# Four layers on eight dense graphs, one core: upper transposes two chunks later in the first half, two chunks of the next graph at each graph's end, and the layer norm in six pieces

## The chip, the core and the metric

One core of one Trainium2 chip. Its engines run their own instruction streams and wait for each other on semaphores: TensorE (PE in the rows; PEld is its weight load), VectorE (DVE), ScalarE (ACT), GpSimd (POOL), and SyncE (SP), which here issues every DMA. The metric is device time in microseconds of one execution, as the median of several runs.

## The reference

x is 8 graphs of 2048 nodes with 64 values each, adj is 8 x 2048 x 2048 in float32. Four layers follow each other, each on a layer norm of x that is cut at zero. The change lies in the first of them alone:

```python
h = jnp.maximum(_layernorm(x, axis=-1), 0.0)
x = x + _L0_gnn_ref(h, adj, L0_gnn_U, L0_gnn_w_scale)

Ws = 0.5 * (W + jnp.swapaxes(W, -1, -2))      # W is adj
A = jax.nn.sigmoid(U @ U.T)                    # the same for every graph
K = Ws * A[None, :, :]
deg = jnp.maximum(K.sum(axis=-1), EPS)
d = jax.lax.rsqrt(deg)
K = K * d[:, :, None] * d[:, None, :]
return w_scale * jnp.einsum('bnm,bmc->bnc', K, x)
```

The other three (attention, a gated recurrent unit, and a normalised Laplacian with a batch norm over all graphs) make the second half of the program, which the change does not touch.

## The kernel before

**Tiles.** K is symmetric. Its 16 x 16 tiles of 128 x 128 are built for the lower half and the diagonal only, in 40 chunks a graph. A chunk is one row block n with up to four column blocks (512 columns; next to the diagonal 128, 256 or 384). `chunks` lists them in ten groups of four: for g = 0 to 3 and k = 0 to g, the rows 4g to 4g+3 at the columns 4k to 4k+3. The last group has its rows in falling order. The tiles above the diagonal are transposes of the finished ones: `uppers` has 36 entries a graph, one for each column block m and row group g, each of 8 transposes of 128 x 128 (a high and a low half of four tiles), or of 6, 4 or 2 in the groups on the diagonal.

**A chunk's way.** (1) PE, `k_step`: transposes adj's column tiles into PSUM (L467), then the product for the sigmoid's argument (L469). (2) ACT, `k_sig` (L775): the sigmoid. DVE, `k_sum` (L1117): adj plus its transpose. (3) DVE, `k_mul` (L1128): sum times sigmoid, with its row sums. (4) ACT, `k_hi` (L784): the float16 high half into `mat`. (5) POOL (L1007): the low half. (6) PE, `upper` (L486): waits until POOL has written the low halves of its group's last chunk, then transposes. (7) ACT, `k_up` (L792): copies that into `mat`, with its row sums. All buffers between these steps have two places, those of the transposed uppers three. So `k_step` of chunk ck waits for the sum and the sigmoid of ck-2, and `k_mul` of ck waits for POOL at ck-2.

**Order.** Each engine's order is written out by hand, chunk by chunk. `ups_at[ck]` says which uppers PE issues behind `k_step` of chunk ck: those of a group whose last chunk is c stand at c+2 to c+5, and the three of the last group stand behind all chunks. ACT takes at chunk ck: sigmoid of ck, the upper copies of ck-1, high half of ck-1. DVE takes: sum of ck, multiplication of ck-1. POOL takes the low halves in order.

**Beside it.** While graph b's K is built, PE multiplies graph b-1's K by its vectors (`y_block`, L500 and L502): 16 product blocks, block i behind `k_step` of the chunk that `Y_AT[i]` names; DVE and POOL add each four up (`y_post` L1139, `y_add` L995 and L999) at the chunks in `Y_POST`. Writing graph b's tiles over those of b-1 waits for the product blocks that read them. DVE also makes the layer norm of h at the chunks in `LN_AT`: `centred` of the first 8 row blocks at 17 and of the other 8 at 21 (six instructions each, L1043 to L1048), the reciprocal root at 27 (L64 to L69), the scaling at 30 (L1054).

**A graph's end.** When the last upper copy is through, DVE sums the row sums, takes the reciprocal root, and scales h (L1169 to L1175), ACT writes the vectors' high half (L808), DVE the low half (L1180), and only then can PE start the graph's products. Loads: SP brings adj in units of two chunks into four places; a place is free when DVE has summed both of its chunks.

Of the kernel before, what the change touches and what calls it, by code (L numbers as in the profile page):

```python
# [15 lines left out]
ALU = mybir.AluOpType  # L16
# [7 lines left out]
P = 128  # L24
# [47 lines left out]
def gnn_kernel(nc, x, adj, U, w_scale, L1W, L1a, W1, b1, W2, b2, W_ih, b_ih, W_hh, b_hh,  # L72
# [25 lines left out]
    with ctx:  # L98
# [175 lines left out]
        LN_AT = (17, 21, 27, 30)  # L274
# [153 lines left out]
        Y_AT = (0, 1, 2, 3, 4, 5, 6, 7, 9, 11, 13, 15, 18, 20, 22, 24)  # L428
        Y_POST = (4, 8, 16, 25)
# [6 lines left out]
        def _(pe):  # L436
# [17 lines left out]
            def k_step(b, ck, beside=None):  # L454
# [16 lines left out]
                if beside is not None:  # L471
                    beside(ck)
                for u in ups_at[ck]:
                    upper(b, u)

            def upper(b, u):

                m, g = uppers[u]
                pe.wait_ge(klo_done, b * NCH + min(CB * (g * (g + 1) // 2 + m // CB) + CB, NCH))
                if not (isinstance(b, int) and b == 0 and u < 3):  # L480
                    pe.wait_ge(kup_done, b * NUP + (u - 2))
                first = max(m + 1, CB * g)
                for n in range(first, CB * g + CB):
                    for part in range(2):
                        c = (n - first) * 2 + part
                        ins = pe.transpose(k_ps[u % 3][:, c * P:(c + 1) * P], mat[:, n, m, part, :], ident16[:, :])  # L486
                ins.then_inc(kup_t, 1)

            def y_block(b, i, part=None):
# [18 lines left out]
            for ck in range(NCH):  # L508
                k_step(0, ck)
            for u in ups_at[NCH]:  # L510
                upper(0, u)
            for b in range(1, B):
                def products(ck):
                    for i in range(NB):
                        if ck == Y_AT[i]:
                            y_block(b - 1, i)

                for ck in range(NCH):
                    k_step(b, ck, products)
                for u in ups_at[NCH]:  # L520
                    upper(b, u)
# [247 lines left out]
        def _(act):  # L769
# [26 lines left out]
            def k_batch(b):  # L796
                for ck in range(NCH + 2):
                    if ck < NCH:
# [4 lines left out]
                    if 1 <= ck <= NCH:  # L803
                        k_hi(b, ck - 1)
                for half in range(2):
# [230 lines left out]
        def _(dve):  # L1036
            def centred(ch, src, dst, blocks):

                s = slice(*blocks)
                wide = [P, blocks[1] - blocks[0], C]  # L1040
                src, sq, xc = src[:, s, :], dst[:, s, :], tmp[:, s, 0:C]
                mean, var = st[:, 0, s], st[:, 1, s]
                ch.link(dve.tensor_reduce(mean, src, AX, ALU.add))  # L1043
                ch.link(dve.tensor_scalar(mean, mean, -1.0 / C, None, ALU.mult))
                ch.link(dve.tensor_tensor(xc, src, mean.unsqueeze(2).to_broadcast(wide), ALU.add))
                ch.link(dve.tensor_tensor(sq, xc, xc, ALU.mult))
                ch.link(dve.tensor_reduce(var, sq, AX, ALU.add))
                ch.link(dve.tensor_scalar(var, var, 1.0 / C, LN_EPS, ALU.mult, ALU.add))  # L1048

# [92 lines left out]
            def k_batch(b, last):  # L1142

                ln = Chain(dve, ln0_step, b * (6 + LN_STEPS))
                for ck in range(NCH + 1):
                    if last is not None and ck in Y_POST:
                        y_post(last, Y_POST.index(ck))
                    if ck < NCH:
                        k_sum(b, ck)
                    if 1 <= ck <= NCH:  # L1150
                        k_mul(b, ck - 1)
                    if ck == LN_AT[0]:
                        dve.wait_ge(x0_in, b * 16 + 16)
# [9 lines left out]

                ch = Chain(dve, deg_step, b * DEG_STEPS)
# [17 lines left out]
                ins.then_inc(v0_done, 1)  # L1182
                assert ch.n == DEG_STEPS, ch.n
# [382 lines left out]
```

## Time and profile before

| | us |
|---|---|
| median of 3 runs | 2687.66 (2686.14 to 2689.59) |
| the profiled execution | 2691.4 |
| its span | 2689.6 |
| first half: K of graph 0, no products beside it | 28.7 to 141.5 |
| first half: K of graphs 1 to 7, products of 0 to 6 | 141.5 to 931.3 |
| the rest, from the products of graph 7 on | 931.3 to 2689.6 |

Times within the span are microseconds from its start. A row of the timeline gives start, duration, engine, line, operation, output and inputs, the number merged into it, and in brackets how long the engine sat idle before it and who ended that wait. A row of the windows gives each engine's busy time in a stretch; PEclk is the granted TensorE clock as a share of its upper level, 2.4 GHz (0.50 is 1.2 GHz).

### The profile page before, as it was taken

The numbers are of one execution on the slowest core, as the hardware profiler recorded it, in microseconds if no ns is written. First come the engines' busy times: TensorE is split into PE (matmuls) and PEld (weight loads), VectorE is DVE, ScalarE is ACT, GpSimd is POOL, SyncE is SP. The second block draws the span as 40 slices with busy tenths as digits, with TensorE's granted clock in tenths as the row PEclk, the third lists the DMA queues.
The fourth block names the chain that finished last, engine by engine and source line by source line (L and its number), as shares of the span: only waits on it lengthen the run. The fifth ranks groups of instructions, "written<-read, shape, count | busy, mean of one in ns | idle before, by whom it ended". The sixth has DMA issues, their size and how long they took to land. (4 is left out here: it accounts for less than half of the span.)

```text
span 2689.6 us, 64842 instructions
## 1 busy us (share of the span) xinstructions
PE 2229.0 (83%) x26865; PEld 1801.2 (67%) x26865; DVE 1884.0 (70%) x4276; ACT 1470.9 (55%) x2842; POOL 475.3 (18%) x472
## 2 busy tenths in 40 slices
PE   4676776757767577999999999999999999999978
PEld 3464554645545465768768768768768768768758
DVE  4665757657576566688688688688688688688554
ACT  3656666566675655447347347447347347348304
POOL 2443545435454300000000000000000000000010
PEclk7687888878788797989989989989989989989986
DMA  5555655656556460034034034034034034034015
GB/s 160 180 158 161 191 169 167 185 153 199 168 165 188 129 220 26 2 117 168 2 118 167 2 118 167 2 120 165 2 120 164 2 122 162 2 122 139 2 45 161
DMA packets 210070, 323.01 MB, mean 120 GB/s; under 512 B 63346, under 2 KB 137202, under 8 KB 209778
## 3 DMA queue, kind: packets, MB, share of 16 engines
q1 hardware_dynamic: 209778, 318.88, 37.8%
q8 instruction: 213, 3.49, 0.5%
q14 instruction: 79, 0.65, 0.1%
HBM read 301.99 MB, written 16.84 MB: 119 GB/s over the span
## 5 line engine op out<-in xcount | busy, mean ns | idle before, releaser
L547 PE MATMUL acc<-vec,mat 128*128 128x130 f16 x4096 | 438.9, 224 | 30.7 <-DVE vec L1371 23.3
L1007 POOL TENSOR_TENSOR mat<-scr,mat 128x512 f16<-128x512 f32 (+3 forms) x320 | 361.0, 1131 | 511.2 <-ACT mat L784 510.4
L549 PE MATMUL acc<-vec,mat 128*128 128x65 f16 x4096 | 425.5, 196 | 0.0
L547 PEld LDWEIGHTS acc<-vec,mat 128*128 128x128 f16 x4096 | 380.7, 100 | 35.3 <-DVE vec L1371 24.6
L549 PEld LDWEIGHTS acc<-vec,mat 128*128 128x128 f16 x4096 | 372.4, 100 | 5.8
L486 PE MATMUL acc<-ident,mat 128*128 128x128 f16 x1920 | 188.8, 253 | 222.4 <-POOL mat L1007 222.4
L622 PE MATMUL acc<-cat,scr 128*128 128x130 f16 x2048 | 354.5, 220 | 15.6 <-DVE scr L1298 15.6
L1117 DVE TENSOR_TENSOR scr<-rows,tp 128x512 f32<-128x512 f32 (+3 forms) x320 | 194.2, 607 | 233.7 <-PE tp L467 222.7
L622 PE MATMUL acc<-vec,scr 128*128 128x130 f16 x2048 | 354.0, 220 | 0.0
L622 PE MATMUL acc<-vec_d,cols 128*128 128x130 f16 x2048 | 353.9, 219 | 0.0
L858 ACT ACTIVATE scr<-cols,s2st 128x512 bf16<-128x512 f32 x512 | 328.7, 715 | 9.9 <-PE acc L622 8.3
L486 PEld LDWEIGHTS acc<-ident,mat 128*128 128x128 f16 x1920 | 137.3, 114 | 274.0 <-POOL mat L1007 242.4
L817 ACT ACTIVATE mat<-tp 128x512 f16<-128x512 f32 x365 | 216.3, 597 | 161.6 <-PE tp L531 160.9
L1192 DVE SCALAR_TENSOR_TENSOR mat<-tp,mat 128x512 f16<-128x512 f32 x365 | 248.4, 689 | 65.6 <-ACT mat L817 49.6
L775 ACT ACTIVATE scr<-acc 128x512 f32<-128x512 f32 (+3 forms) x320 | 169.6, 530 | 216.3 <-PE acc L469 214.4
L500 PE MATMUL acc<-vec,mat 128*128 128x128 f16 x2048 | 223.5, 232 | 55.6 <-DVE vec L1180 53.3
L1128 DVE SCALAR_TENSOR_TENSOR scr<-scr 128x512 f32<-128x512 f32 (+3 forms) x320 | 245.6, 767 | 25.5 <-POOL mat L1007 25.4
L792 ACT ACTIVATE mat<-acc 128x1024 f16<-128x1024 f16 (+3 forms) x288 | 253.5, 882 | 11.0 <-PE acc L486 11.0
L531 PE MATMUL tp<-ident,rows 128*128 128x128 f32 x1460 | 231.2, 282 | 30.0 <-DVE mat L1192 20.8
L500 PEld LDWEIGHTS acc<-vec,mat 128*128 128x128 f16 x2048 | 197.1, 106 | 81.7 <-DVE vec L1180 54.9
L784 ACT ACTIVATE mat<-scr 128x512 f16<-128x512 f32 (+3 forms) x320 | 182.7, 571 | 98.1 <-DVE scr L1128 97.6
L502 PE MATMUL acc<-vec,mat 128*128 128x64 f16 x2048 | 217.5, 203 | 0.0
(247 smaller groups left out, 4535.8 us busy)
## 6 DMA issues: line engine op xcount, KB each, us to landing
rows<-in_adj_dram SPq DMA_DIRECT2D x384, 512.0 KB, 4.7
cols<-in_adj_dram SPq DMA_DIRECT2D x96, 512.0 KB, 5.3
cols<-in_adj_dram SPq DMA_DIRECT2D x32, 384.0 KB, 4.5
rows<-in_adj_dram SPq DMA_DIRECT2D x32, 256.0 KB, 2.6
x_scratch<-xt SPq DMA_DIRECT2D x16, 512.0 KB, 3.4
v_scratch<-yred SPq DMA_DIRECT2D x8, 520.0 KB, 2.9
mat<-v_scratch SPq DMA_DIRECT2D x8, 520.0 KB, 6.1
cat<-in_x_dram SPq DMA_DIRECT2D x8, 512.0 KB, 4.3
```

Source lines behind the costliest of these rows:

```text
L486: ins = pe.transpose(k_ps[u % 3][:, c * P:(c + 1) * P], mat[:, n, m, part, :], ident16[:, :])
L500: pe.matmul(y_ps[:, o:o + P], mat[:, j, i, 0, :], vec[:, j, 0:2 * C], start=(j == 0), stop=False, skip_group_check=True)
L502: ins = pe.matmul(y_ps[:, o:o + C], mat[:, j, i, 1, :], vec[:, j, 0:C], start=False, stop=(j == NB - 1), skip_group_check=True)
L531: ins = pe.transpose(t_bank(c, wide)[:, j * P:(j + 1) * P], rows[:, i % 2, (CB * k + j) * P:(CB * k + j + 1) * P], ident[:, :])
L547: pe.matmul(a[:, o:o + 2 * D], mat[:, j, i, 0, :], vec[:, j, :], start=(j == 0), stop=False, skip_group_check=True)
L549: ins = pe.matmul(a[:, o:o + D], mat[:, j, i, 1, :], vec[:, j, 0:D], start=False, stop=(j == NB - 1), skip_group_check=True)
L622: ins = pe.matmul(a[:, s // 3, (s % 3) * 2 * D:(s % 3 + 1) * 2 * D], m[:, g % (2 * RING), i * P:(i + 1) * P], v[:, j, :], start=False, sto ...
L792: act.activation(mat[:, m, first:CB * g + CB, :, :], k_ps[u % 3][:, 0:(CB * g + CB - first) * 2 * P].rearrange("p (n s c) -> p n s c", s=2 ...
L858: act.activation(large_b[:, g % (2 * RING), :], s1row[:, q * 512:(q + 1) * 512], ACT.Relu, bias=s2st[:, j:j + 1], scale=STEEP).then_inc(po ...
L1007: pool.tensor_tensor(mat[:, n, m0:m1, 1, :], k_f32_b[:, ck % 2, 0:(m1 - m0) * P].rearrange("p (i c) -> p i c", c=P), mat[:, n, m0:m1, 0, : ...
L1128: dve.scalar_tensor_tensor(out=k_f32_b[:, ck % 2, 0:w], in0=a_sum_b[:, ck % 2, 0:w], scalar=0.5 * MAT_SCALE, in1=s_sig_b[:, ck % 2, 0:w], ...
L1192: dve.scalar_tensor_tensor(out=mat[:, CB * k:CB * k + CB, i, 1, :], in0=t_bank(c, wide).rearrange("p (j c) -> p j c", c=P), scalar=MAT_SCA ...
```

## The change

It moves instructions and adds none. The moves:

- Uppers stand at c+4 to c+7 behind their group's last chunk c, not c+2 to c+5, cut off at the end by hand: two at chunk 38, two at 39, four behind all chunks. The last group's three come in the order 14, 13, 12, and each waits only for the last chunk that it reads, not for the whole group.
- Chunks 0 and 1 of graph b+1 (`AHEAD = 2`) are begun at graph b's end: on PE and ACT between the last uppers, their sums on DVE ahead of the degree, the multiplication of chunk 0 between the scaling of h and the vectors' low half, that of chunk 1 behind it.
- The layer norm's two `centred` halves become `moved` and `spread`, three instructions each, at chunks 13, 16, 19 and 22; root and scaling stay at 27 and 30.
- `Y_AT` and `Y_POST` spread the product blocks to chunk 27; on ACT the high half of the last chunk comes ahead of the last four upper copies.

```diff
     uppers = [(m, g) for g in range(NQ) for k in range(g + 1) for m in range(CB * k, min(CB * k + CB, CB * g + CB - 1))]
+    uppers[1 - CB:] = uppers[:-CB:-1]
...
-        ups_at[min(CB * block + CB + 1 + m % CB, NCH if m // CB == NQ - 1 else NCH - 1)].append(u)
+        ups_at[min(CB * block + CB + 3 + m % CB, NCH - 1)].append(u)
+    ups_at[NCH - 1], ups_at[NCH] = [NUP - 6, NUP - 5], [NUP - 4, NUP - 3, NUP - 2, NUP - 1]
+    ups_at[NCH - 2] = [NUP - 8, NUP - 7]
...
-        LN_AT = (17, 21, 27, 30)
+        LN_AT = (13, 16, 19, 22, 27, 30)
+        AHEAD = 2
...
-        Y_AT = (0, 1, 2, 3, 4, 5, 6, 7, 9, 11, 13, 15, 18, 20, 22, 24)
-        Y_POST = (4, 8, 16, 25)
+        Y_AT = (0, 1, 2, 3, 5, 6, 8, 9, 11, 13, 15, 17, 20, 22, 25, 27)
+        Y_POST = (4, 10, 18, 28)
...
-                pe.wait_ge(klo_done, b * NCH + min(CB * (g * (g + 1) // 2 + m // CB) + CB, NCH))
+                if m // CB == NQ - 1:
+                    pe.wait_ge(klo_done, b * NCH + NCH - 1 - (m % CB))
+                else:
+                    pe.wait_ge(klo_done, b * NCH + CB * (g * (g + 1) // 2 + m // CB) + CB)
...
+            def k_graph(b):
                 for ck in range(NCH):
-                    k_step(b, ck, products)
-                for u in ups_at[NCH]:
+                    if b == 0 or ck >= AHEAD:
+                        k_step(b, ck)
+                    if b > 0:
+                        for i in range(NB):
+                            if ck == Y_AT[i]:
+                                y_block(b - 1, i)
+                    for u in ups_at[ck]:
+                        upper(b, u)
+                for t, u in enumerate(ups_at[NCH]):
+                    if b + 1 < B and 1 <= t <= AHEAD:
+                        k_step(b + 1, t - 1)
                     upper(b, u)
```

**PE, inside a graph.** Graph 0, from chunk 9 (L467 and L469 are `k_step`, L486 is `upper`; `rows` and `cols` hold adj's tiles, `mat` the finished K). Before:

```order
L467 MATMUL tp<-ident,cols 128x128
L467 MATMUL tp<-ident,rows 128x128
L469 MATMUL acc<-yred,vec_d 128x256
L486 MATMUL acc<-ident,mat 128x128 x8
L467 MATMUL tp<-ident,cols 128x128 x2
L467 MATMUL tp<-ident,rows 128x128
L469 MATMUL acc<-yred,vec_d 128x384
```

After (`k_step` is L472 and L474, `upper` is L489), from the same chunk:

```order
L472 MATMUL tp<-ident,cols 128x128
L472 MATMUL tp<-ident,rows 128x128
L474 MATMUL acc<-yred,vec_d 128x256
L489 MATMUL acc<-ident,mat 128x128 x2
L472 MATMUL tp<-ident,cols 128x128 x2
L472 MATMUL tp<-ident,rows 128x128
L474 MATMUL acc<-yred,vec_d 128x384
L472 MATMUL tp<-ident,cols 128x128 x3
L472 MATMUL tp<-ident,rows 128x128
L474 MATMUL acc<-yred,vec_d 128x512
L489 MATMUL acc<-ident,mat 128x128 x8
```

The group of chunks 4 to 7 is complete with chunk 7; its first eight transposes stood behind chunk 9 and now stand behind chunk 11.

**DVE, the first half of the layer norm** (L1043 to L1048; L1117 and L1128 are the sum and the multiplication of a chunk). Before:

```order
L1128 SCALAR_TENSOR_TENSOR scr,bn_sum<-scr 128x512
L1043 TENSOR_REDUCE st<-cat 128x8
L1044 TENSOR_SCALAR st<-st 128x8
L1045 TENSOR_TENSOR tmp<-cat,st 128x8x64
L1046 TENSOR_TENSOR cat<-tmp 128x8x64
L1047 TENSOR_REDUCE st<-cat 128x8
L1048 TENSOR_SCALAR st<-st 128x8
L1117 TENSOR_TENSOR scr<-rows,tp 128x512
```

After (sum and multiplication are L1135 and L1146):

```order
L1051 TENSOR_REDUCE st<-cat 128x8
L1052 TENSOR_SCALAR st<-st 128x8
L1053 TENSOR_TENSOR tmp<-cat,st 128x8x64
L1135 TENSOR_TENSOR scr<-rows,tp 128x512
L1146 SCALAR_TENSOR_TENSOR scr,bn_sum<-scr 128x512
...
L1059 TENSOR_TENSOR cat<-tmp 128x8x64
L1060 TENSOR_REDUCE st<-cat 128x8
L1061 TENSOR_SCALAR st<-st 128x8
L1135 TENSOR_TENSOR scr<-rows,tp 128x512
```

Six instructions between two chunks became three, three chunks, and three more.

**ACT, the end of a graph** (L775 is the sigmoid, L784 the high half, L792 an upper's copy, L808 the vectors). Before, from the sigmoid of chunk 39:

```order
L775 ACTIVATE scr<-acc 128x128
L792 ACTIVATE mat,bn_sum<-acc 128x1024
L784 ACTIVATE mat<-scr 128x2x128
L792 ACTIVATE mat,bn_sum<-acc 128x1024 x2
L784 ACTIVATE mat<-scr 128x128
L792 ACTIVATE mat,bn_sum<-acc 128x768
L792 ACTIVATE mat,bn_sum<-acc 128x512
L792 ACTIVATE mat,bn_sum<-acc 128x256
L808 ACTIVATE vec<-tmp 128x8x64 x2
```

After (sigmoid L782, high half L791, copy L799, vectors L818):

```order
L782 ACTIVATE scr<-acc 128x128
L799 ACTIVATE mat,bn_sum<-acc 128x1024 x2
L791 ACTIVATE mat<-scr 128x2x128
L799 ACTIVATE mat,bn_sum<-acc 128x1024 x2
L791 ACTIVATE mat<-scr 128x128
L799 ACTIVATE mat,bn_sum<-acc 128x1024
L782 ACTIVATE scr<-acc 128x128
L799 ACTIVATE mat,bn_sum<-acc 128x256
L782 ACTIVATE scr<-acc 128x256
L799 ACTIVATE mat,bn_sum<-acc 128x512
L799 ACTIVATE mat,bn_sum<-acc 128x768
L818 ACTIVATE vec<-tmp 128x8x64 x2
```

Two more full upper copies stand behind chunk 39's sigmoid than before, and the sigmoids of the next graph's first two chunks stand among the last copies.

## Rows read from the trace of the kernel before

**Rows 1.** Windows of the whole span: each engine's busy us (instructions), PEclk, DMA, GB/s

```profile
28.70:141.50 112.80, 72.86 (x418) 47.44 (x418) 72.84 (x164) 72.25 (x155) 45.13 (x40) 0.62 0.61 189
141.50:931.30 789.80, 545.25 (x6494) 421.80 (x6494) 510.59 (x1169) 500.58 (x1077) 361.75 (x336) 0.83 0.58 172
931.30:2689.60 1758.30, 1605.86 (x19916) 1327.68 (x19916) 1292.55 (x2916) 896.73 (x1609) 66.65 (x82) 0.92 0.28 94
```

**Rows 2.** Waits, 366.7 to 930 us: engine, line, releaser, us in total, times, longest

```profile
PE acc L486 <- POOL mat L1007: 137.1, 45, 7.8
...
PE acc L500 <- DVE vec L1180: 33.0, 5, 6.6
```

**Rows 3.** Windows of one graph's period (PE, PEld, DVE, ACT, POOL), graph 3

```profile
368.16:392.94 24.78, 23.45 (x357) 19.56 (x358) 13.14 (x32) 10.94 (x25) 10.98 (x13) 0.91 0.64 180
392.94:415.32 22.38, 17.98 (x228) 13.87 (x226) 17.34 (x35) 16.20 (x35) 13.08 (x12) 0.92 0.59 180
415.32:447.24 31.92, 19.70 (x217) 14.79 (x214) 24.09 (x53) 19.99 (x44) 14.86 (x14) 0.79 0.63 194
447.24:475.11 27.87, 16.56 (x135) 11.87 (x133) 12.94 (x33) 22.89 (x50) 12.63 (x11) 0.81 0.52 156
475.11:480.91 5.80, 0.00 (x1) 0.01 (x1) 5.17 (x19) 1.40 (x4) 0.00 (x0) 0.50 0.40 91
```

**Rows 4.** Timeline of PE: a chunk's start, its product block, the next upper

```profile
380.12 0.63 PE L467 MATMUL tp<-ident,cols 128*128 128x128 f32 x4
...
381.01 0.23 PE L500 MATMUL acc<-vec,mat 128*128 128x128 f16 x1
...
382.38 0.50 PE L486 MATMUL acc<-ident,mat 128*128 128x128 f16 x6
```

**Rows 5.** Timeline of ACT: one chunk with an upper copy, start to start

```profile
459.21 0.60 ACT L775 ACTIVATE scr<-acc 128x512 f32<-128x512 f32 x1
459.69 1.03 ACT L792 ACTIVATE mat<-acc 128x1024 f16<-128x1024 f16 x1
...
461.21 0.61 ACT L775 ACTIVATE scr<-acc 128x512 f32<-128x512 f32 x1
```

**Rows 6.** Timeline of DVE: second half of the norm, then the root, each to the next sum

```profile
419.07 0.68 DVE L1043 TENSOR_REDUCE st<-cat 128x8 f32<-128x512 f32 x1
...
422.82 0.56 DVE L1117 TENSOR_TENSOR scr<-rows,tp 128x384 f32<-128x384 f32 x1
...
435.37 1.12 DVE L64 TENSOR_SCALAR st<-st 128x16 int32<-128x16 int32 x1
...
440.29 0.69 DVE L1117 TENSOR_TENSOR scr<-rows,tp 128x512 f32<-128x512 f32 x1
```

**Rows 7.** Groups by form, 368.16 to 480.91, then two such multiplications in time

```profile
L1128 DVE SCALAR_TENSOR_TENSOR scr<-scr 128x512 f32<-128x512 f32 x28 | 24.1, 860 | 1.1 <-POOL mat L1007 1.1
...
386.42 1.32 DVE L1128 SCALAR_TENSOR_TENSOR scr<-scr 128x512 f32<-128x512 f32 x1
...
388.47 0.68 DVE L1128 SCALAR_TENSOR_TENSOR scr<-scr 128x512 f32<-128x512 f32 x1
```

**Rows 8.** Timeline of PE: the next graph's first product, behind the degree

```profile
480.91 0.29 PE L500 MATMUL acc<-vec,mat 128*128 128x128 f16 x1 [6.61 <-DVE vec L1180]
```

**Rows 9.** Windows of graph 0, cut at the same chunks, its last 5.80 us left out

```profile
28.75:52.30 23.55, 16.50 (x71) 9.24 (x72) 12.61 (x31) 11.46 (x27) 8.81 (x9) 0.50 0.93 305
52.30:75.05 22.75, 17.01 (x99) 11.24 (x98) 16.31 (x29) 15.10 (x32) 9.53 (x8) 0.65 0.52 156
75.05:106.80 31.75, 19.54 (x119) 12.92 (x118) 23.45 (x54) 20.77 (x45) 14.66 (x12) 0.66 0.64 195
106.80:135.70 28.90, 19.82 (x135) 14.01 (x133) 15.33 (x33) 23.51 (x50) 12.14 (x11) 0.68 0.52 151
```

**Rows 10.** Timeline of PE: graph 0's waits for POOL in its first two windows

```profile
40.29 0.82 PE L486 MATMUL acc<-ident,mat 128*128 128x128 f16 x6 [1.86 <-POOL mat L1007]
...
49.44 1.04 PE L486 MATMUL acc<-ident,mat 128*128 128x128 f16 x8 [3.24 <-POOL mat L1007]
```

More of the change, by code:

```diff
@@ L88, in gnn_kernel @@
         block = g * (g + 1) // 2 + m // CB
-        ups_at[min(CB * block + CB + 1 + m % CB, NCH if m // CB == NQ - 1 else NCH - 1)].append(u)
+        ups_at[min(CB * block + CB + 3 + m % CB, NCH - 1)].append(u)
+    ups_at[NCH - 1], ups_at[NCH] = [NUP - 6, NUP - 5], [NUP - 4, NUP - 3, NUP - 2, NUP - 1]
+    ups_at[NCH - 2] = [NUP - 8, NUP - 7]
+    assert sorted(u for ups in ups_at for u in ups) == list(range(NUP))
     TCH = NB * NQ
@@ L452, in _, with k_step @@
             pe.wait_ge(set_dve, SET_DVE)
-            def k_step(b, ck, beside=None):
+            def k_step(b, ck):
                 n, k = chunks[ck]
@@ L505, in y_block @@
                     ins.then_inc(y_done, 1)
-            for ck in range(NCH):
-                k_step(0, ck)
-            for u in ups_at[NCH]:
[L511 to L516, printed above, removed]
-                for ck in range(NCH):
-                    k_step(b, ck, products)
-                for u in ups_at[NCH]:
+            def k_graph(b):
+                for ck in range(NCH):
+                    if b == 0 or ck >= AHEAD:
[9 more added lines that the diff above has]
+                        k_step(b + 1, t - 1)
                     upper(b, u)
+            for b in range(B):
+                k_graph(b)
             def a_chunk(b, c, wide):
@@ L796, in k_batch @@
             def k_batch(b):
-                for ck in range(NCH + 2):
-                    if ck < NCH:
+                for ck in range(NCH + 1):
+                    if (b == 0 or ck >= AHEAD) and ck < NCH:
                         k_sig(b, ck)
@@ L802, in k_batch @@
                             k_up(b, u)
-                    if 1 <= ck <= NCH:
                         k_hi(b, ck - 1)
+                for t, u in enumerate(ups_at[NCH]):
+                    if b + 1 < B and 1 <= t <= AHEAD:
+                        k_sig(b + 1, t - 1)
+                    k_up(b, u)
                 for half in range(2):
@@ L1036, in _, with moved, spread @@
         def _(dve):
-            def centred(ch, src, dst, blocks):
+            def moved(ch, src, blocks):
                 s = slice(*blocks)
-                wide = [P, blocks[1] - blocks[0], C]
-                src, sq, xc = src[:, s, :], dst[:, s, :], tmp[:, s, 0:C]
-                mean, var = st[:, 0, s], st[:, 1, s]
+                src, xc, mean = src[:, s, :], tmp[:, s, 0:C], st[:, 0, s]
                 ch.link(dve.tensor_reduce(mean, src, AX, ALU.add))
                 ch.link(dve.tensor_scalar(mean, mean, -1.0 / C, None, ALU.mult))
-                ch.link(dve.tensor_tensor(xc, src, mean.unsqueeze(2).to_broadcast(wide), ALU.add))
+                ch.link(dve.tensor_tensor(xc, src, mean.unsqueeze(2).to_broadcast([P, blocks[1] - blocks[0], C]), ALU.add))
+            def spread(ch, dst, blocks):
+                s = slice(*blocks)
+                sq, xc, var = dst[:, s, :], tmp[:, s, 0:C], st[:, 1, s]
                 ch.link(dve.tensor_tensor(sq, xc, xc, ALU.mult))
@@ L1048, in centred @@
                 ch.link(dve.tensor_scalar(var, var, 1.0 / C, LN_EPS, ALU.mult, ALU.add))
+            def centred(ch, src, dst, blocks):
+                moved(ch, src, blocks)
+                spread(ch, dst, blocks)
             def scaled(dst, ready, blocks):
@@ L1147, in k_batch @@
                         y_post(last, Y_POST.index(ck))
-                    if ck < NCH:
+                    if (b == 0 or ck >= AHEAD) and ck < NCH:
                         k_sum(b, ck)
-                    if 1 <= ck <= NCH:
+                    if (b == 0 or ck > AHEAD) and ck >= 1:
                         k_mul(b, ck - 1)
@@ L1153, in k_batch @@
                         dve.wait_ge(x0_in, b * 16 + 16)
-                        centred(ln, h, h, (0, 8))
+                        moved(ln, h, (0, 8))
                     if ck == LN_AT[1]:
-                        centred(ln, h, h, (8, NB))
+                        spread(ln, h, (0, 8))
                     if ck == LN_AT[2]:
+                        moved(ln, h, (8, NB))
+                    if ck == LN_AT[3]:
+                        spread(ln, h, (8, NB))
+                    if ck == LN_AT[4]:
                         rsqrt(ln, dve, rstd, var, tn)
-                    if ck == LN_AT[3]:
+                    if ck == LN_AT[5]:
                         scaled(h, h0_ready, (0, 8))
@@ L1162, in k_batch @@
                 assert ln.n == 6 + LN_STEPS, ln.n
+                if b + 1 < B:
+                    for ck in range(AHEAD):
+                        k_sum(b + 1, ck)
                 ch = Chain(dve, deg_step, b * DEG_STEPS)
@@ L1182, in k_batch @@
                 ins.then_inc(v0_done, 1)
+                if b + 1 < B:
+                    for ck in range(1, AHEAD):
+                        k_mul(b + 1, ck)
                 assert ch.n == DEG_STEPS, ch.n
```

7 lines of the change are left out of this document (3 added, 4 removed).

## The prediction

> **What bounds the kernel now.** I read the windows of the whole span first [rows 1]: seven equal periods take 789.80 us, 112.8 each, graph 0 takes 112.80, and the change touches nothing behind 931.3. So the question is what a period costs. In it no engine is full: of 112.8 us PE is busy some 78, DVE 73, ACT 71.5, POOL 52 (each column of the second row by seven). The table of waits says where PE's 35 idle us go [rows 2]: over five periods 137.1 us in uppers that wait for POOL, so 27.4 a period in nine waits, and 33.0 before the first product, 6.6 a period. The timeline shows the pattern: the first upper of each group waits, the others of the group do not; the longest such wait is 7.8 us [rows 2]. The wait is a latency, not POOL's load. An upper stands two chunks behind the last chunk that it reads, and that chunk's way (sum, multiplication, high half behind an upper copy on ACT, low half on POOL) is longer. While PE stands in its queue at the upper, it starts no further `k_step`, and the other engines run dry in turn.
>
> I cut a period at the same chunks everywhere: stage A from the first product block to chunk 11's `k_step`, B to chunk 20's, C to chunk 31's, D to the last upper copy, E the degree chain: 24.78, 22.38, 31.92, 27.87 and 5.80, sum 112.75 [rows 3].
>
> **Part by part.** The new floor of a stage is the busiest engine's work in it, since with the uppers two chunks later nothing waits at the head of PE's queue for something that is only just under way.
>
> Does the later place suffice? A chunk with a full upper costs ACT 2.00 us, the slowest pace without products [rows 5], and a chunk with a product costs PE 0.89 + 1.37 = 2.26 without an upper [rows 4]. Two chunks more are thus at least 4.0 us of lead. Of 27.4 us in nine waits the longest is 7.8 [rows 2], so the other eight have 2.45 on the mean. The longest holds the reciprocal root, which keeps DVE from 435.37 to 440.29 [rows 6], and there DVE's own work sets the pace (stage C). I price what is left of the waits at nothing in A, and at 0.5 us in C and in D.
>
> Stage A. Wait 1.33 (24.78 less PE's 23.45 busy); the rest is PE end to end. It leaves: chunk 1's `k_step` 0.9, one of nine product blocks 1.4 (blocks 0 to 8 stood before chunk 11, now 0 to 7), two full uppers 0.9 (start to start some 0.46). 23.45 - 3.2 = 20.2.
>
> Stage B. The work on PE is the same 17.98, with four product blocks as before. DVE has 17.34 with one half of the layer norm. An undisturbed half takes 3.75 [rows 6]; now three of four pieces stand here, so half a half more than the whole one before, up to 1.9 by itself; I take 0.9, since the whole half of before had run beside POOL and POOL's share of it may fall away when it is cut: 18.2. Two engines at 18 with buffers two deep do not mesh perfectly; I add 1.8. B = 20.0.
>
> Stage C. DVE has 24.09: a half norm (3.75), the root (4.92), the chunks. One of two pieces leaves (1.9), and the scaling (1.3) comes in, which fell just behind the cut before: 23.5. PE's 19.7 and ACT's 20.0 fit beneath. With 0.5 left over, C = 24.0.
>
> Stage D. ACT is busy 22.89 of 27.87, and the whole of that remains; the two sigmoids of the next graph add 0.6. The two extra copies behind chunk 39 are the same copies, only later. With 0.5, D = 24.0.
>
> Stage E. The two chunks ahead do not fill this gap: PE issues them between the last uppers and is idle afterwards as before, 6.6 us [rows 8], and ACT's backlog lets PE run dry a little sooner. Their worth is in A. The multiplication of chunk 0 stands in the chain, 0.3. E = 6.1.
>
> Together 20.2 + 20.0 + 24.0 + 24.0 + 6.1 = 94.3, against 112.75: 18.45 less, times seven 129.
>
> Graph 0 [rows 9] has no products. A: its two waits go, 1.86 and 3.24 [rows 10], 23.55 - 5.1 = 18.45, as its start hangs on the first loads. B: DVE 16.31 + 0.9 = 17.2, plus 1.3. C: DVE 23.45 - 1.9 + 1.3 + 0.5 = 23.4. D: ACT 23.51 + 0.6 + 0.5 = 24.6. E 6.1. Sum 91.1 against 112.75: 21.7 less.
>
> 129.2 + 21.7 = 150.9. Made against the profiled execution, 2691.4 - 150.9 = 2540.5; the median of the runs stands 3.7 below it, so 2537.
>
> What else moves: SP's loads. A place comes free when DVE has summed its two chunks, so loads keep the kernel's pace. The core takes 172 GB/s in a period [rows 1], at 94.3 us it would be 206, and graph 0's start shows 305 [rows 9]. In D, where a chunk will need 0.5 MB in 2.0 us at first, 250 is wanted; three units of lead cover the rest. I price the loads at nothing; were they late, it is a wait of PE for DMA in stage C or D. The product blocks spread to chunk 27 are read before the tiles are written over: the uppers of rows 12 to 15 begin at chunk 31. The clock: PE runs at 1.2 GHz behind its long waits (four transposes in `k_step` take 0.63 at the upper level [rows 4]; graph 0 had 0.50 to 0.68 granted [rows 9]). Fewer waits should raise the granted clock, which I count nowhere, as PE sets only stage A, where it is 0.91 already.
>
> **Rivals.** (1) *DVE and POOL get in each other's way.* The same multiplication takes 0.68 or 1.32, mean 0.86 [rows 7]; the long ones overlap a low half on POOL, as in the row at 386.42. The Trainium skill, SBUF — State Buffer, "Who interferes with whom", has the rule: a DVE instruction with two SBUF inputs and a GpSimd one that reads SBUF share an interface, and the second to issue blocks until the first is done; the trace agrees, since 1.32 is close to twice 0.68. POOL's 52 us in 94 instead of 113 make overlaps likelier, and the rule speaks against the change. If all of the sixteen wide multiplications in B and C take the long form, they cost 16 x (1.32 - 0.86) = 7.4 us a period; with a fifth on top for the layer norm's own instructions of two inputs, 9 us. Then a period is 103, and the kernel 2537 + 8 x 9 = 2609. For it: these stages are DVE's. Against it: the multiplication then mostly waits for POOL's earlier low half, so they do not start together.
>
> (2) *More than the forecast.* If B to D lose their reserve (1.8 + 0.5 + 0.5) and the same sixteen multiplications take their short form, 16 x (0.86 - 0.68) = 2.9, a period is 88.6, and the kernel 2537 - 8 x 5.7 = 2491.
>
> (3) *Slower.* The waits are not latency but pace: if each low half came later by as much as the uppers were moved, because ACT's queue puts two more copies ahead of it at each turn, then PE waits its 27.4 as before, and only the costs remain: two more full copies behind chunk 39's sigmoid on ACT, 1.0 each [rows 5], and 0.3 in E. 8 x 2.3 = 18, and 2688 + 18 = 2706. It decides once less than 2.3 of the 27.4 us a period goes. Against it: ACT's copies are one a chunk at either place.
>
> (4) *It doesn't do it:* within 0.2%, if PE waits for DVE's sums where it waited for POOL, and DVE is held by ACT. ACT and DVE are busy less than two thirds of a period, which speaks against it.
>
> **How the numbers follow.** The forecast, 2500 to 2575, gets 0.70; what lies between it and rival 1 (2575 to 2612) 0.16; what lies between it and rival 2 (2480 to 2500) 0.08; slower 0.03, no change 0.03. The range 2490 to 2600 takes in most of the first two neighbours and leaves out under 2 in 10. A difference of 0.2% (5.4 us) is about what a measurement of this kernel can tell from none. Faster 0.94, same 0.03, slower 0.03.
>
> **What would show it.** Right: the period near 94; waits of L489 for POOL under 3 us a period, from 27.4; ACT without gaps over a microsecond in D; the wait before the first product still 6 to 8 us; DVE over 75% busy, the granted clock over 0.9 in graph 1 to 7. Rival 1: the wide multiplication's mean over 1.1 us. Wrong: new waits of `k_step` for DVE or ACT that add to more than 15 us a period, or for DMA at all; D longer than 26 us.

## The result and the profile after

The changed kernel takes 2597.6 us (median of 4 runs, 2596.62 to 2600.42) against 2688.6 before (4 runs, 2686.14 to 2691.54): 0.9663 of it, 95% interval 0.9646 to 0.9680. That is 91 us less. The forecast was 2537, or 151 less. The measured time lies 2.4 us inside the upper end of the range, 2600, and in the band from 2575 to 2612 that had 0.16 of the chance. The profiled execution took 2600.4 us, its span is 2598.6. All stage figures below are of graph 3 of a profiled execution.

The windows of the whole span, as [rows 1]: graph 0, the seven periods with products, the rest.

```profile
28.75:126.45 97.70, 71.61 (x421) 44.10 (x421) 73.35 (x168) 70.84 (x156) 45.69 (x40) 0.78 0.71 218
126.45:839.80 713.35, 561.93 (x6498) 423.92 (x6499) 531.38 (x1166) 490.64 (x1076) 377.09 (x336) 0.82 0.63 190
839.80:2598.60 1758.80, 1604.72 (x19912) 1328.21 (x19910) 1292.00 (x2915) 896.79 (x1609) 66.74 (x82) 0.92 0.29 94
```

A period is 101.9 us, not 112.8 and not the 94.3 of the sum; graph 0 takes 97.7, not 112.8 and not 91.1. The rest is as long as it was. DVE's busy time has grown: 531.4 / 7 = 75.9 us a period, from 73.

The groups by line in the same seven periods (busy us and mean ns, then the idle time before them and who ended it), answering to [rows 2]:

```profile
L504 PE MATMUL acc<-vec,mat 128*128 128x128 f16 x1796 | 189.0, 231 | 57.7 <-DVE vec L1207 57.0 <-DVE yq L1157 0.7
L791 ACT ACTIVATE mat<-scr 128x512 f16<-128x512 f32 (+2 forms) x280 | 163.1, 583 | 161.0 <-DVE scr L1146 134.5 <-PE acc L506 25.5
L489 PE MATMUL acc<-ident,mat 128*128 128x128 f16 x1680 | 162.2, 247 | 29.0 <-ACT mat L799 28.3
L472 PE MATMUL tp<-ident,cols 128*128 128x128 f32 x839 | 158.3, 310 | 71.4 <-DVE scr L1135 51.9 <-ACT scr L782 12.8 <-issue 6.7
```

PE no longer stands idle before the uppers (L489) for POOL: the 29.0 us, 4.1 a period, are waits for ACT to empty the PSUM places, where the kernel before had 27.4 us a period for POOL alone. Their weight loads still wait for POOL, 44.1 us in 68 waits of at most 1.4 us, beneath PE's other work. One wait is new: `k_step` (L472) for DVE's sum, 51.9 us or 7.4 a period. Another has grown: ACT's high half (L791) waits for DVE's multiplication 134.5 us, or 19 a period, where the kernel before had 86.0 us in its seven periods, or 12. The gap before the first product (L504) is 57.0 us in eight waits, 7.1 each.

The windows of one period, cut at the chunks of [rows 3]:

```profile
330.65:352.12 21.47, 21.10 (x307) 17.90 (x307) 11.60 (x26) 8.91 (x19) 9.58 (x10) 0.87 0.64 183
352.12:371.75 19.63, 17.07 (x226) 13.10 (x226) 18.13 (x34) 15.38 (x36) 12.33 (x12) 0.97 0.60 186
371.75:398.24 26.49, 20.22 (x247) 15.05 (x246) 23.70 (x52) 19.53 (x43) 14.84 (x14) 0.89 0.75 234
398.24:426.90 28.66, 22.89 (x152) 15.35 (x152) 16.86 (x38) 25.04 (x58) 17.14 (x15) 0.62 0.60 184
426.90:432.75 5.85, 0.00 (x0) 0.00 (x1) 5.28 (x21) 1.26 (x3) 0.00 (x0) 0.50 0.39 90
```

| stage | before | sum of the forecast | after |
|---|---|---|---|
| A | 24.78 | 20.2 | 21.47 |
| B | 22.38 | 20.0 | 19.63 |
| C | 31.92 | 24.0 | 26.49 |
| D | 27.87 | 24.0 | 28.66 |
| E | 5.80 | 6.1 | 5.85 |

Stages A, B and E are within 1.3 us. C is 2.5 over. D did not shrink at all. Where the time at the end of C (which ends at 398.24) and in D goes is seen in the timelines of ACT and of DVE:

```profile
396.98 0.63 ACT L791 ACTIVATE mat<-scr 128x512 f16<-128x512 f32 x1 [3.20 <-DVE scr L1146]
...
401.06 0.63 ACT L791 ACTIVATE mat<-scr 128x512 f16<-128x512 f32 x1 [1.02 <-DVE scr L1146]
...
404.78 0.63 ACT L791 ACTIVATE mat<-scr 128x512 f16<-128x512 f32 x1 [2.60 <-DVE scr L1146]
405.32 0.58 ACT L782 ACTIVATE scr<-acc 128x512 f32<-128x512 f32 x1
```

```profile
390.81 1.12 DVE L64 TENSOR_SCALAR st<-st 128x16 int32<-128x16 int32 x1
...
395.05 0.69 DVE L1157 TENSOR_REDUCE yq<-acc 128x256 f32<-128x512 f32 x1
...
399.50 1.52 DVE L1146 SCALAR_TENSOR_TENSOR scr<-scr 128x512 f32<-128x512 f32 x1 [0.33 <-POOL mat L1017]
...
400.95 2.22 DVE L1072 SCALAR_TENSOR_TENSOR cat<-tmp,st 128x512 f32<-128x512 f32 x2
```

The root runs from 390.81 to 395.05, the sum of the last products follows, and at 400.95 the scaling takes 2.22 us (two of 0.68 would be 1.3). ACT stands idle for 3.20 us at the end of C, and for 1.02 and 2.60 us in D, meanwhile. From 405.32 on it has no gap:

```profile
405.32:426.90 21.58, 16.44 (x122) 11.37 (x121) 10.37 (x28) 21.58 (x50) 11.27 (x10) 0.66 0.65 196
```

So ACT, which sets the pace of the last 21.6 us, starved just ahead of them.

### The profile page after: what moved, and what is told of

It reads as the page before. It is cut to its first block and busy times, and to the rows that moved or that the text cites. A ratio compares the mean times of both kernels' runs of the same rounds, so it can differ in the third digit from the quotient of the medians.

```text
span 2598.6 us, 64835 instructions
## 1 busy us (share of the span) xinstructions
PE 2243.3 (86%) x26865; PEld 1800.6 (69%) x26865; DVE 1904.7 (73%) x4276; ACT 1459.5 (56%) x2842; POOL 491.3 (19%) x472
## 5 line engine op out<-in xcount | busy, mean ns | idle before, releaser
L554 PE MATMUL acc<-vec,mat 128*128 128x130 f16 x4096 | 439.5, 225 | 30.6 <-DVE vec L1401 23.3
L1017 POOL TENSOR_TENSOR mat<-scr,mat 128x512 f16<-128x512 f32 (+3 forms) x320 | 370.1, 1162 | 403.6 <-ACT mat L791 403.6
L1146 DVE SCALAR_TENSOR_TENSOR scr<-scr 128x512 f32<-128x512 f32 (+3 forms) x320 | 244.0, 762 | 58.8 <-POOL mat L1017 57.5
L791 ACT ACTIVATE mat<-scr 128x512 f16<-128x512 f32 (+3 forms) x320 | 186.4, 583 | 177.8 <-DVE scr L1146 151.0
L1135 DVE TENSOR_TENSOR scr<-rows,tp 128x512 f32<-128x512 f32 (+3 forms) x320 | 193.9, 606 | 109.0 <-issue 52.5
L504 PE MATMUL acc<-vec,mat 128*128 128x128 f16 x2048 | 220.1, 230 | 59.9 <-DVE vec L1207 57.0
L472 PE MATMUL tp<-ident,cols 128*128 128x128 f32 x960 | 188.0, 318 | 86.2 <-DVE scr L1135 58.8
L799 ACT ACTIVATE mat<-acc 128x1024 f16<-128x1024 f16 (+3 forms) x288 | 261.8, 923 | 0.0
L504 PEld LDWEIGHTS acc<-vec,mat 128*128 128x128 f16 x2048 | 195.1, 105 | 81.2 <-DVE vec L1207 58.9
L1029 POOL TENSOR_TENSOR yred<-cat 128x1024 f32<-128x1024 f32 x8 | 19.2, 2404 | 1086.2 <-DVE cat L1072 1086.2
L489 PE MATMUL acc<-ident,mat 128*128 128x128 f16 x1920 | 188.7, 249 | 33.0 <-ACT mat L799 31.8
L629 PEld LDWEIGHTS acc<-cat,scr 128*128 128x128 f16 x2048 | 199.4, 97 | 24.5 <-DVE scr L1328 20.3
```

The costliest lines, as they stand in the source:

```text
L504: pe.matmul(y_ps[:, o:o + P], mat[:, j, i, 0, :], vec[:, j, 0:2 * C], start=(j == 0), stop=False, skip_group_check=True)
L554: pe.matmul(a[:, o:o + 2 * D], mat[:, j, i, 0, :], vec[:, j, :], start=(j == 0), stop=False, skip_group_check=True)
L629: ins = pe.matmul(a[:, s // 3, (s % 3) * 2 * D:(s % 3 + 1) * 2 * D], m[:, g % (2 * RING), i * P:(i + 1) * P], v[:, j, :], start=False, sto ...
L799: act.activation(mat[:, m, first:CB * g + CB, :, :], k_ps[u % 3][:, 0:(CB * g + CB - first) * 2 * P].rearrange("p (n s c) -> p n s c", s=2 ...
L1017: pool.tensor_tensor(mat[:, n, m0:m1, 1, :], k_f32_b[:, ck % 2, 0:(m1 - m0) * P].rearrange("p (i c) -> p i c", c=P), mat[:, n, m0:m1, 0, : ...
L1135: dve.tensor_tensor(a_sum_b[:, ck % 2, 0:w], strip[:, (ck // 2) % SLOTS, n % 2, 0:w], tp[:, ck % 2, 0:w], ALU.add).then_inc(asum_done, 1)
```

## The experiments

Each experiment's time stands beside runs of the kernel before on the same chip. The changed kernel is the base of all but the last.

**The parts, one by one.** Uppers alone: nothing of the next graph ahead, products and norm where they were.

```diff
-        LN_AT = (13, 16, 19, 22, 27, 30)
-        AHEAD = 2
+        LN_AT = (17, 17, 21, 21, 27, 30)
+        AHEAD = 0
...
-        Y_AT = (0, 1, 2, 3, 5, 6, 8, 9, 11, 13, 15, 17, 20, 22, 25, 27)
-        Y_POST = (4, 10, 18, 28)
+        Y_AT = (0, 1, 2, 3, 4, 5, 6, 7, 9, 11, 13, 15, 18, 20, 22, 24)
+        Y_POST = (4, 8, 16, 25)
...
-                if b + 1 < B:
+                if b + 1 < B and AHEAD:
                     k_mul(b + 1, 0)
```

> Only the uppers stand later (and ACT's order of the last copies with them); no chunk of the next graph is begun early, the product blocks stand where they stood before, and the layer norm is again in two halves, at chunks 17 and 21. If the waits for POOL were what cost (my forecast's mechanism), this one part brings two thirds or more of the 91 us: 2610 to 2635. If the parts only work together, it brings less than half: above 2645.

It took 2597.5 us, 0.9668 of before (0.9640 to 0.9696): the whole of the change's gain, and faster than the first branch's 2610 to 2635. PE stands idle for POOL nowhere in its seven periods.

The other way round, the uppers back and all else kept:

```diff
-        ups_at[min(CB * block + CB + 3 + m % CB, NCH - 1)].append(u)
-    ups_at[NCH - 1], ups_at[NCH] = [NUP - 6, NUP - 5], [NUP - 4, NUP - 3, NUP - 2, NUP - 1]
-    ups_at[NCH - 2] = [NUP - 8, NUP - 7]
+        ups_at[min(CB * block + CB + 1 + m % CB, NCH - 1)].append(u)
+    ups_at[NCH - 1], ups_at[NCH] = [NUP - 5, NUP - 4], [NUP - 3, NUP - 2, NUP - 1]
```

> The changed kernel with the uppers back at two to five chunks behind their group, everything else kept (the last group's own order and waits too). Uppers alone brought all of the 91 us (2597.5), so without them little should be left: if the rest is worth nothing by itself, 2680 to 2692; if the rest is worth something that the uppers' part also reaches (pieces of the norm shorten the waits for POOL), 2655 to 2680.

2677.7 us, 0.9967 (0.9949 to 0.9986): 9 us (4 to 14) are all that the other parts bring by themselves. In its seven periods PE waits for POOL 165.4 us, where the kernel before had 191.5 in as many waits:

```profile
PE acc L488 <- POOL mat L1016: 165.4, 63, 7.0
```

The three other parts, taken out singly (`AHEAD = 0`; `LN_AT = (17, 17, 21, 21, 27, 30)`; `Y_AT` and `Y_POST` of before):

> The changed kernel without the next graph's two chunks at a graph's end. By my sum they are worth one k_step on PE at the start of a period and nothing at its end: 0.9 to 1.6 us in each of seven periods, so 2604 to 2609. If they fill the gap behind the last copies, they are worth more: above 2620.

> The changed kernel with the layer norm's halves whole again, at chunks 17 and 21. If DVE's long pieces starve ACT, the two cost some 2 us each more than four short ones, 3 to 5 us a period: 2620 to 2640. If buffers two deep cover a half as well as a piece, the time stays within 8 us of 2598.

> The changed kernel with the product blocks and their sums at the chunks of before. The last sum then stands at 25, not between root and scaling at 28, but blocks stand where PE is busiest. If the run of DVE's pieces at 27 to 30 costs, 1 to 2 us a period come back: 2582 to 2592. If PE's spread products are worth more, 2600 to 2610.

They took 2602.2 (0.9686, 0.9654 to 0.9718), 2608.3 (0.9708, 0.9675 to 0.9742) and 2602.8 us (0.9682, 0.9649 to 0.9716), against the change's 0.9663. Each interval overlaps the change's own, so a worth of 5, 11 and 5 us is an indication and no more. The first lies just below its expected 2604 to 2609. The second lies between its branches, over 2606 and under 2620. The third lies within 2600 to 2610: the products' place was not worth moving back.

**The place of DVE's long pieces.** The root in four pieces (2, 3, 3 and 3 instructions) and the scaling in halves, moved behind the place where ACT fills up:

```diff
+            ROOT_AT, ROOT_CUT, SCALE_AT = (31, 32, 33, 34), (2, 5, 8, 11), (36, 37)
...
-                    if ck == LN_AT[4]:
-                        rsqrt(ln, dve, rstd, var, tn)
-                    if ck == LN_AT[5]:
+                    if ck in ROOT_AT:
+                        t = ROOT_AT.index(ck)
+                        for step in roots_of(ln)[((0,) + ROOT_CUT)[t]:ROOT_CUT[t]]:
+                            step()
+                    if ck == SCALE_AT[0]:
                         scaled(h, h0_ready, (0, 8))
+                    if ck == SCALE_AT[1]:
                         scaled(h, h0_ready, (8, NB))
```

> The changed kernel with the layer norm's root in four pieces at chunks 31 to 34 and its scaling at 36 and 37, in the stretch in which ACT is busy without a gap and DVE half of it. Theory A (the forecast missed since the root, the sum of the products and the scaling on DVE at chunks 27 to 30 leave ACT idle for some 7 us just ahead of the stretch that ACT's own work fills): 4 to 6 us a period come back, 2550 to 2568. Theory B (DVE and POOL in each other's way everywhere): at most 1 us a period, 2590 or more.

2577.9 us, 0.9595 (0.9555 to 0.9636): some 18 us less than the change (0.9663 - 0.9595 = 0.0068 of 2689), a little over 2 a period. It lies between the branches: stage C gained 3.2 us, but D, in which ACT's gaps should have gone, grew by 1.0.

```profile
363.80:387.08 23.28, 18.88 (x245) 14.10 (x246) 20.36 (x43) 19.52 (x43) 14.98 (x14) 1.00 0.85 264
387.08:416.71 29.63, 20.16 (x152) 13.14 (x152) 21.58 (x47) 25.60 (x58) 15.58 (x15) 0.76 0.62 181
```

C fell to 23.3, but D is 29.6, with chunks 2.46 us apart instead of 2.00. One such round, from the timelines of POOL, DVE and ACT:

```profile
394.81 1.16 POOL L1017 TENSOR_TENSOR mat<-scr,mat 128x512 f16<-128x512 f32 x1 [1.29 <-ACT mat L791]
```

```profile
395.21 1.30 DVE L1146 SCALAR_TENSOR_TENSOR scr<-scr 128x512 f32<-128x512 f32 x1
```

```profile
396.56 0.63 ACT L791 ACTIVATE mat<-scr 128x512 f16<-128x512 f32 x1 [0.34 <-DVE scr L1146]
```

POOL's low half is under way when the multiplication of the next chunk starts, and that takes 1.30 instead of 0.68; its end at 396.51 is POOL's end, 395.97, and 0.54 more. Only then can ACT take the high half, and POOL the next low half at 397.27. Multiplication, high half and low half of successive chunks run in turn, though no semaphore says so. That was rival 1's mechanism, and the runs with POOL only writing, below, test it.

The whole norm where PE's products set the pace: `LN_AT = (3, 5, 7, 9, ...)`, the root in pieces at 12, 13, 15 and 17, the scaling at 20 and 21.

> The changed kernel with the whole layer norm in the stretch in which PE's products set the pace: its four pieces at chunks 3, 5, 7 and 9, the root in four at 12, 13, 15 and 17, the scaling at 20 and 21. DVE was busy 11.6 of 21.5 us there. If the place of DVE's work is what the forecast missed, stage C falls to 21 and stage D to 23 to 25 us, and the kernel to 2535 to 2560, below the 2578 of the root moved to the end. If contention with POOL sets the pace wherever the norm stands, 2575 to 2595.

2599.6 us, 0.9670 (0.9638 to 0.9703): no gain, and slower than either branch had it. Stages C and D did fall, from 55.2 to 48.6 together, and A and B rose by as much:

```profile
327.05:352.01 24.96, 21.36 (x307) 17.69 (x307) 17.43 (x35) 8.80 (x19) 9.69 (x10) 0.90 0.56 159
352.01:374.69 22.68, 19.23 (x225) 14.63 (x226) 19.71 (x42) 15.43 (x36) 12.57 (x12) 0.85 0.66 192
374.69:396.22 21.53, 19.85 (x245) 15.21 (x246) 18.25 (x39) 19.19 (x41) 14.18 (x13) 0.92 0.84 251
396.22:423.33 27.11, 20.66 (x152) 13.81 (x152) 14.51 (x34) 25.02 (x58) 15.98 (x15) 0.75 0.65 196
```

DVE is busy 17.4 of 25.0 us in A and still the stage is 3.5 longer. So DVE's idle time elsewhere in the stage did not pay for the pieces of the norm there. The norm's subtraction and square take 1.44 and 1.17 us in this stage; whether that, or the two places between the engines, costs the time, this run does not separate.

**POOL's reads.** POOL writes zeros as the low half and reads nothing from SBUF:

```diff
-                    pool.tensor_tensor(mat[:, n, m0:m1, 1, :],
-                                       k_f32_b[:, ck % 2, 0:(m1 - m0) * P].rearrange("p (i c) -> p i c", c=P),
-                                       mat[:, n, m0:m1, 0, :], ALU.subtract).then_inc(klo_done, 1)
+                    pool.memset(mat[:, n, m0:m1, 1, :], 0.0).then_inc(klo_done, 1)
```

> The changed kernel with POOL writing zeros as the low half (the tiles' low parts are left out of the computation), so that it reads nothing from SBUF. If DVE's multiplication and POOL's low half block each other, so that multiplication, high half and low half run in turn, this alone gives 5 us or more a period: the wide multiplication's mean falls from 0.88 to 0.70 and the kernel is below 2560. If they only share a bound elsewhere (ACT in stage D, DVE's pieces), under 2 us a period: above 2580. A shorter instruction on POOL is part of the gain in either case.

2513.8 us, 0.9351 (0.9319 to 0.9382), 84 us below the change: the first branch, with 10 us a period where it asked for 5. That run has two causes in it, since the write takes 0.53 us and the low half 1.16. The second one keeps POOL's step long: the same write twice, the second waiting for the first.

> As the run in which POOL only writes zeros as the low half (the tiles' low parts are left out of the computation), but it writes them twice, the second time behind the first, so that a chunk's step on POOL is again some 1.15 us long and still reads nothing. That run's 84 us were from two things at once. If POOL's read of SBUF holds up DVE, nearly all stays: 2515 to 2535. If the shorter step on POOL was what helped, nearly all is lost: 2575 or more.

2514.8 us, 0.9349 (0.9322 to 0.9376). The length of POOL's step is worth nothing that can be told; its read is worth all of the 84 us. The groups by form in seven periods of this run (L1147 is the multiplication, L1054, L1060 and L1073 the norm's subtraction, square and scaling):

```profile
L1147 DVE SCALAR_TENSOR_TENSOR scr<-scr 128x512 f32<-128x512 f32 x196 | 134.9, 688 | 22.6 <-POOL mat L1020 21.7 <-ACT scr L783 0.4 <-DVE scr L1136 0.2
...
L1054 DVE TENSOR_TENSOR tmp<-cat,st 128x512 f32<-128x512 f32 x14 | 9.7, 693 | 0.5
L1060 DVE TENSOR_TENSOR cat<-tmp 128x512 f32<-128x512 f32 x14 | 9.6, 686 | 0.0
...
L1073 DVE SCALAR_TENSOR_TENSOR cat<-tmp,st 128x512 f32<-128x512 f32 x14 | 9.0, 683 | 0.0
```

The same operations in the changed kernel, and POOL's low half:

```profile
L1017 POOL TENSOR_TENSOR mat<-scr,mat 128x512 f16<-128x512 f32 x196 | 267.6, 1373 | 152.5 <-ACT mat L791 152.5
L1146 DVE SCALAR_TENSOR_TENSOR scr<-scr 128x512 f32<-128x512 f32 x196 | 174.1, 888 | 28.3 <-POOL mat L1017 27.9
...
L1053 DVE TENSOR_TENSOR tmp<-cat,st 128x512 f32<-128x512 f32 x14 | 22.4, 1600 | 0.5
...
L1059 DVE TENSOR_TENSOR cat<-tmp 128x512 f32<-128x512 f32 x14 | 17.9, 1275 | 0.0
L1072 DVE SCALAR_TENSOR_TENSOR cat<-tmp,st 128x512 f32<-128x512 f32 x14 | 15.5, 1147 | 0.0
```

Each of these DVE operations has two inputs in SBUF and runs beside POOL's low halves, and each is longer in the changed kernel, the norm's more than the multiplication. The scaling of h at a graph's end has two as well, but POOL is idle there, and it takes 0.684 in both kernels. The sums, which read one input from PSUM, take 0.69 in both. And the stages with POOL only writing:

```profile
299.38:319.61 20.23, 20.23 (x306) 17.11 (x306) 10.01 (x26) 9.61 (x21) 8.70 (x20) 0.90 0.70 191
319.61:336.49 16.88, 16.49 (x227) 12.73 (x226) 14.24 (x34) 14.52 (x32) 8.86 (x18) 1.00 0.72 216
336.49:358.94 22.45, 18.61 (x246) 14.02 (x246) 19.15 (x52) 19.51 (x43) 12.01 (x24) 0.98 0.87 279
358.94:385.47 26.53, 20.80 (x152) 13.95 (x152) 14.53 (x38) 25.02 (x58) 14.04 (x27) 0.69 0.67 199
```

DVE's root, sum and scaling stand where they stand in the change, but C and D are 49.0 us together instead of 55.2, and ACT's three gaps there are 1.16, 1.17 and 0.34 us instead of 3.20, 1.02 and 2.60. They were mostly a product of the blocking, not of the order.

**A version that keeps the result.** The sigmoid goes back into its PSUM bank, so that the multiplication reads one input from SBUF:

```diff
+                if not known(b, ck - 1):
+                    pe.wait_ge(kf_done, b * NCH + (ck - 1))
                 pe.matmul(s_ps[:, ck % 2, 0:(m1 - m0) * P], u_st[:, n * P:(n + 1) * P],
...
-                if not known(b, ck - 1):
-                    act.wait_ge(kf_done, b * NCH + (ck - 1))
-                act.activation(s_sig_b[:, ck % 2, 0:w], s_ps[:, ck % 2, 0:w], ACT.Sigmoid,
+                act.activation(s_ps[:, ck % 2, 0:w], s_ps[:, ck % 2, 0:w], ACT.Sigmoid,
...
-                                         scalar=0.5 * MAT_SCALE, in1=s_sig_b[:, ck % 2, 0:w], op0=ALU.mult,
+                                         scalar=0.5 * MAT_SCALE, in1=s_ps[:, ck % 2, 0:w], op0=ALU.mult,
```

> The changed kernel, with the sigmoid written back into its PSUM bank, so that DVE's multiplication reads one input from SBUF and one from PSUM; POOL computes its low half as ever, and PE's next product into that bank waits for the multiplication, not for the sigmoid. If two SBUF inputs on DVE against POOL's reads are the trouble, the wide multiplication's mean falls from 0.88 to 0.70 and POOL's from 1.37 to 1.16, and half to most of the 84 us comes, 2530 to 2560; what stays is the layer norm's share and the later start of PE's product. If the pace is set elsewhere, 2590 to 2605.

2566.8 us, 0.9542 (0.9506 to 0.9578). The durations are as expected:

```profile
L1017 POOL TENSOR_TENSOR mat<-scr,mat 128x512 f16<-128x512 f32 x196 | 227.1, 1159 | 178.7 <-ACT mat L791 178.7
...
L1146 DVE SCALAR_TENSOR_TENSOR scr<-scr,acc 128x512 f32<-128x512 f32 x196 | 133.3, 680 | 6.7 <-POOL mat L1017 6.3 <-DVE scr L1135 0.4
```

The time is just outside the 2530 to 2560: some 31 to 33 us of the 84. The norm's subtraction, square and scaling still take 1.15, 0.77 and 1.18, and the table of waits has PE's product for the sigmoid waiting for the multiplication, 76.9 us between 126 and 800 us, which I take for the price of the shared bank:

```profile
PE acc L476 <- DVE scr L1146: 76.9, 97, 3.9
```

With the root and scaling late as well:

> Sigmoid in PSUM and the layer norm's root and scaling at chunks 31 to 37 together. With the multiplication no longer held up by POOL, the later pieces of the norm fit beneath ACT's work in stage D, which they did not before (0.5 us a chunk for five chunks there): 15 to 35 us below the run with the sigmoid in PSUM alone, 2505 to 2535. If they still interfere, within 8 us of it.

2544.9 us, 0.9460 (0.9433 to 0.9488), the best kernel here that computes the whole of it, 145 us below before and some 54 below the change. The late root and scaling are worth 22 us here, within the 15 to 35 expected, though 2505 to 2535 was missed, which had counted on a faster base. They are worth 18 us without the PSUM sigmoid; the two cannot be told apart, so that the pieces fit better without the blocking is not shown.

**The fourth corner.** The kernel before, with POOL writing twice:

> The kernel before, with POOL writing zeros twice in place of the low half (the tiles' low parts are left out of the computation), as in the run with the changed kernel that came to 2514.8. It gives the fourth corner: what the change is worth where POOL never holds up DVE. If the before had the hindrance hidden beneath PE's waits for POOL, it gains little there, 10 to 35 us, so 2655 to 2680, and the change is worth 140 to 165 without the hindrance, as the forecast's sum had it. If the hindrance cost the kernel before as much as the changed one, it comes to 2600 to 2615 and the change is worth some 91 either way.

2626.3 us, 0.9776 (0.9704 to 0.9848). Between the branches: the blocking cost the kernel before some 60 us (the interval allows 41 to 80), the changed one 84. Without it the change is worth 2626.3 - 2514.8 = 111 us (115 by the ratios, with both intervals 94 to 135). That is more than 91 by little more than the noise, and less than the 140 to 165 of the first branch. PE's waits for POOL are there without the blocking too:

```profile
PE acc L487 <- POOL mat L1010: 150.3, 63, 5.5
```

## Why the prediction was right and where it was not

**The bottleneck and its removal: right.** PE's 27.4 us a period of waiting for POOL were a latency at the head of its queue. Two chunks' distance removes them, in the changed kernel and in the run with the uppers alone, which has all of the gain; and they are no product of the blocking, since the kernel before keeps 150 us of its 191 with POOL only writing. Rival 3 (slower) and rival 4 (no change) fell with that.

**The next graph's two chunks: right.** The gap before the first product is 7.1 us (forecast: 6 to 8), and the run without them shows no worth beyond the one `k_step`, with the noise as large as that. **The loads: right.** The periods take 190 GB/s, and no wait for a DMA stands in their table of waits.

**The size: 91 us, not 151.** The step that failed is the one that opened "Part by part": the new floor of a stage is the busiest engine's work in it, with 0.5 us for all else in C and in D. Three things are in the missing 60, and they overlap.

*Stage D, 28.7 for 24.0, and stage C, 26.5 for 24.0*, hold 7.2 of the 7.8 us by which graph 3 is over. ACT's own work in D was under-counted: 25.0, not 22.9 + 0.6, as two upper copies, a high half and a sigmoid that fell ahead of the cut before now trail into it. The rest of D is idle time of ACT, 1.02 and 2.60 us around the scaling, where the sum had 0.5. In C DVE is busy 23.7 us, as summed, but idle for 2.8 and not 0.5, and behind the root ACT has its gap of 3.20 us. I had seen the root there, priced it as DVE's work in C, and not asked what ACT has to do meanwhile.

*The blocking of DVE and POOL.* It was rival 1, with the right mechanism, a price of 9 us a period and 0.16 of the chance for the ground between. Its 2609 stands nearer to the measured time than my 2537, but in part by luck. The runs give 84 us for the blocking in the changed kernel, 10 a period. But of that some 60 were already in the kernel before, inside the durations and waits that I read, so the 84 are not the miss; the change adds 24 to it (with the interval of the last run, 4 to 43). The sign that I named was the wrong one: the wide multiplication's mean is 0.89, not over 1.1. What grew is the norm's operations (the subtraction from 1.15 to 1.60, the scaling from 0.69 to 1.15), POOL's low half a little (from 1.31 to 1.37), and waits between them. The norm's subtraction, square and scaling in the seven periods of the kernel before:

```profile
L1045 DVE TENSOR_TENSOR tmp<-cat,st 128x512 f32<-128x512 f32 x14 | 16.0, 1146 | 0.5
...
L1046 DVE TENSOR_TENSOR cat<-tmp 128x512 f32<-128x512 f32 x14 | 12.5, 892 | 0.5
...
L1054 DVE SCALAR_TENSOR_TENSOR cat<-tmp,st 128x512 f32<-128x512 f32 x14 | 9.0, 686 | 0.0
```

The half norm of 3.75 us was not undisturbed either, as I had called it: by their means its six instructions are busy 3.2 us where POOL only writes. The run with POOL writing long has a period of (759.4 - 115.3) / 7 = 92.0 us against the 94.3 of the forecast. So the total of the sum is reached only where the blocking is gone, and there it agrees in part by luck: stage B takes 16.9 us for 20.0, and stage D 26.5 for 24.0.

*Stage A, 21.5 for 20.2.* The first two product blocks stand behind each other now and both run while PE's clock is at 1.2 GHz (0.50 granted) after the gap: 330.65 to 335.76 for two, 2.55 each, where the kernel before had 2.55 and 1.8 with a `k_step` between them.

**The clock: wrong.** I expected it over 0.9 in the periods; it is 0.82, from 0.83. In stage D it is granted 0.62, with PE busy 22.89 of 28.66 us in pieces between its waits. In the last 21.6 us, at 0.66, ACT has no gap, so that no wait for PE costs time there. In graph 0 the clock rose from 0.62 to 0.78.

**The signs.** Of those for being right, the waits for POOL and the gap before the first product came true. The period of 94, ACT without gaps in D, DVE over 75% busy (74.5%) and the clock did not. Of the signs of being wrong one came true: D is longer than 26 us.

**Rival 2** (2491, with the multiplications short and all reserve gone) is not reached by any run. The two runs with POOL only writing, which leave the low parts out, come within 23 us of it, 2514.

## What to carry to other kernels

When an instruction waits at the head of an in-order queue for something that is merely under way, move it later by more than that latency; do this alone first, since here it had the whole gain, and the other parts of the change none on top that could be told. Then do not take the busiest engine's work as the new time: with two places between engines, ask for each long piece on one engine what the engine that sets the pace holds to do meanwhile, above all just ahead of a stretch that it fills. And look at durations as well as waits: an operation with two SBUF inputs that takes 1.3 where it can take 0.68 has a wait in it that no table of waits lists.

## What the runs showed of the hardware

POOL's reads from SBUF and DVE operations with two inputs in SBUF hold each other up, in both orders. DVE's multiplication behind POOL's low half takes 1.30 (0.54 after POOL's end); POOL's low half behind DVE's multiplication takes 1.70 instead of 1.16, as at 405.49, with the multiplication at 405.48:

```profile
405.49 1.70 POOL L1017 TENSOR_TENSOR mat<-scr,mat 128x512 f16<-128x512 f32 x1 [1.30 <-ACT mat L791]
```

The Trainium skill, SBUF — State Buffer, "Who interferes with whom", has it so, with the distinction that a GpSimd instruction that only writes does not interfere. These runs agree: with POOL writing, 1.05 us a chunk, the multiplication's mean is 0.688; with one of its inputs in PSUM and POOL reading, 0.680, and POOL's low half falls to 1.159. Operations with one input are not all free of POOL: the root's first instruction (L64) takes 0.65 us in the changed kernel and 0.17 with POOL only writing, but its second (L65) 0.17 and 0.34; no run here separates that. I had not expected the size of the whole: 84 of 2598 us. DVE's busy time falls from 75.9 to 63.1 us a period, 12.8, where the period becomes 9.9 shorter. Nor had I expected that doubling POOL's step from 0.53 to 1.05 us costs nothing that can be measured (2513.8 and 2514.8).
